# Routing stage of a fused transformer kernel: the token norm of half 0 taken tile by tile, the rotation constants in one product, fillers on TensorE in set-up, and one weight load on another queue

### Which function is being tuned?

```python
# L0: every sample has its own expert (Wi: 128x512, Wo: 512x128)
h = gelu(einsum('bsh,bhi->bsi', x, Wi[idx]) + bi[idx][:, None, :])
r = einsum('bsi,bih->bsh', h, Wo[idx]) + bo[idx][:, None, :] + x
x = layernorm(r) * gamma[idx][:, None, :] + beta[idx][:, None, :]
# L1: columns in groups of four, turned by theta and phi of the sample
x = stack([x0*ct + x1*st, -x0*st + x1*ct, x2*cp + x3*sp, -x2*sp + x3*cp], -1)
# L2: layer norm, norm over the 32 rows of a sample, a style from the subject, top 2 of 8 experts
h = layernorm(x) * ln_g + ln_b
h_norm = (h - h.mean(1)) * rsqrt(h.var(1) + 1e-08)
hyp = relu(subj_emb[subject] @ hyp_w1 + hyp_b1) @ hyp_w2 + hyp_b2
g, b = split(relu(hyp @ sty_w1 + sty_b1) @ sty_w2 + sty_b2, 2)
h = h_norm * (softplus(g) + 1e-08)[:, None, :] + b[:, None, :]
gates, chosen = top_k(softmax(h @ router_w), 2)        # gates divided by their sum
x = x + sum_over_chosen(gate * (relu(h @ exp_w1 + exp_b1) @ exp_w2 + exp_b2))
# L3: adaptive layer norm from the time step, 16-head attention with bias and mask, feed-forward
x = x + attention(layernorm(x) * (1 + scale) + shift) @ Wo + bo
x = x + gelu2((layernorm(x) * g2 + beta2) @ W1 + b1) @ W2 + b2
```

### What does the change do?

ScalarE issues tile 0's four down-weight loads on its own queue at the start. All rotation constants come from one product of a 32x128 pattern (`strip`) with the constants set apart by tile (`rot_by_tile`). VectorE makes the one-hot rows and the split table ahead of the angles, and TensorE does the gamma and beta products of tiles 0 to 3 and eleven products whose results nobody reads (`keep_busy`) among the small set-up products. The token norm of half 0 is done for each tile by itself, under L0 of the following tiles; the last step, scale and shift, moves from VectorE (two passes of 512 columns) to ScalarE (one activation per sample). Half 1 keeps its pass over 512 columns. The orders of all engines around it change accordingly.

```diff
-        of_sample = place("of_sample", [B, N])
+        strip = place("strip", [B, J, S])
+        tile_of = place("tile_of", [B, T])
+        strip_of = place("strip_of", [B, J])
+        rot_by_tile = place("rot_by_tile", [B, T, 8])
...
+        GB_BANK = (2, 3, 6, 7)
...
-            experts = []
             for j in range(J):
-                experts.append(sp.value_load(ids[0:1, j:j + 1], min_val=0, max_val=E - 1) * F)
-                l0_wi(j, experts[j])
+                l0_wi(j, sp.value_load(ids[0:1, j:j + 1], min_val=0, max_val=E - 1) * F)
             sp.wait_ge(words_ready, 1)
+            experts = None
             for t in range(T):
                 last = experts
                 if t + 1 < T:
@@ -379,8 +383,9 @@
                         l0_wi((t + 1) * J + j, experts[j])
                 if t >= TSLOTS:
                     sp.wait_ge(o_done, t + 1 - TSLOTS)
-                for j in range(J):
-                    l0_wo(t * J + j, last[j])
+                if t:
+                    for j in range(J):
+                        l0_wo(t * J + j, last[j])
...
-            def token_norm(hv):
-
-                pool.wait_ge(svar_ready, hv + 1)
+            def token_norm_tile(t):
+
+                pool.wait_ge(svar_ready, t + 1)
+                own = slice(t * J, (t + 1) * J)
+                power(sums[:, 2, own], sums[:, 1, own], 1e-8, srstd_ready, token_veps[:, own])
+
+            def token_norm():
+
+                pool.wait_ge(svar_ready, 5)
                 power(sums[:, 2, :], sums[:, 1, :], 1e-8, srstd_ready, token_veps)
...
-            for t in range(5):
+            for t in range(4):
                 row_norm(t)
                 turned_norm(t)
-            token_norm(0)
+                if t:
+                    token_norm_tile(t - 1)
+            row_norm(4)
+            token_norm_tile(3)
+            turned_norm(4)
...
+            act.wait_ge(d_ids, 16)
+            for b in range(J):
+                e = act.value_load(ids[0:1, b:b + 1], min_val=0, max_val=E - 1)
+                act.dma_start(l0_w[:, b, F:2 * F], wo_d[:, bass.ds(e * F, F)]).then_inc(d_wo[0], 16)
...
-            def layer_scale(hv):
-                act.wait_ge(nt_done, 4 * hv + 4)
-                if hv:
-                    act.wait_ge(hf_ready, 1)
-                act.activation(cen[:, :], bank[NT_BANK[hv]][:, :], ACT.Identity,
+            def layer_scale_tile(t):
+                act.wait_ge(nt_done, t + 1)
+                own = slice(t * P, (t + 1) * P)
+                act.activation(cen[:, own], bank[NT_BANK[0]][:, own], ACT.Identity,
                                scale=col("ln_g"), bias=col("ln_b")).then_inc(h_ready, 1)
 
-            def squares(hv):
-                act.wait_ge(cen_ready, hv + 1)
+            def squares_tile(t):
+                act.wait_ge(cen_ready, t + 1)
+                own = slice(t * P, (t + 1) * P)
+                act.activation(sq[:, own], cen[:, own], ACT.Square).then_inc(sq_ready, 1)
+
+            def affine_tile(t):
+
+                act.wait_ge(scale_ready, t + 1)
+                for b in range(t * J, (t + 1) * J):
+                    w = slice(b * S, (b + 1) * S)
+                    ins = act.activation(hf[:, w], cen[:, w], ACT.Identity, scale=sums[:, 2, b:b + 1], bias=affine[:, 1, b:b + 1])
+                ins.then_inc(hf_ready, 1)
...
-            gelu(0)
             gamma_beta(0)
             gamma_beta(1)
             style_hidden()
+            gelu(0)
             gelu(1)
+            h_copy(0)
             gamma_beta(2)
-            gamma_beta(3)
-            h_copy(0)
+            softplus()
             gelu(2)
             h_copy(1)
-            softplus()
-            for t in range(2, 5):
-                gelu(t + 1)
-                h_copy(t)
-            layer_scale(0)
+            layer_scale_tile(0)
+            squares_tile(0)
+            gelu(3)
+            h_copy(2)
+            affine_tile(0)
+            layer_scale_tile(1)
+            squares_tile(1)
+            gamma_beta(3)
+            gelu(4)
+            h_copy(3)
+            affine_tile(1)
+            layer_scale_tile(2)
+            squares_tile(2)
+            gelu(5)
+            h_copy(4)
+            affine_tile(2)
+            layer_scale_tile(3)
+            squares_tile(3)
             gelu(6)
-            squares(0)
+            affine_tile(3)
             h_copy(5)
+            rows_out(0)
             gelu(7)
             h_copy(6)
             fresh_rows()
-            rows_out(0)
             h_copy(7)
             router_exp(0)
             time_embedding()
-            layer_scale(1)
-            squares(1)
+            layer_scale()
+            squares()
...
-            dve.tensor_scalar(subj[:, :], ids_f[0:B, B:2 * B], small("sample_row", B), None,
-                              ALU.is_equal).then_inc(subj_ready, 1)
             link(dve.tensor_tensor(digits[:, :], ids_f[:, 0:B], small("digit"), ALU.mult))
             link(dve.tensor_reduce(words_f[:, :], digits[:, :].rearrange("p (t j) -> p t j", j=J), AX.X, ALU.add))
             dve.tensor_copy(words[:, :], words_f[:, :]).then_inc(words_ready, 1)
+            dve.tensor_scalar(subj[:, :], ids_f[0:B, B:2 * B], small("sample_row", B), None,
+                              ALU.is_equal).then_inc(subj_ready, 1)
+            lookup = ident[0:B, 0:B].rearrange("b (t j) -> b t j", j=J)
+            dve.tensor_reduce(tile_of[:, :], lookup, AX.X, ALU.add)
+            link(dve.tensor_reduce(strip_of[:, :], ident[0:B, 0:B].rearrange("b (t j) -> b j t", j=J), AX.X, ALU.add))
+            dve.tensor_copy(strip[:, :, :], strip_of[:, :].unsqueeze(2).broadcast_to([B, J, S]))
+            dve.tensor_scalar(by_sample(onehot[:, :]), per_sample(ids_f[0:K2, 0:B]), small("expert_row", K2), None,
+                              ALU.is_equal).then_inc(onehot_ready, 1)
+            dve.wait_ge(table_hi_ready, 1)
+            dve.tensor_tensor(table[LO:K2, :], table_raw[LO:K2, :], table[LO:K2, :].bitcast(F32),
+                              ALU.subtract).then_inc(table_ready, 1)
...
+            link(dve.tensor_scalar(rot_row[:, 6:8], sin_cos[:, :, 0], -1.0, None, ALU.mult))
+            dve.tensor_tensor(rot_by_tile[:, :, :], rot_row[:, :].unsqueeze(1).broadcast_to([B, T, 8]),
+                              tile_of[:, :].unsqueeze(2).broadcast_to([B, T, 8]), ALU.mult).then_inc(rot_row_ready, 1)
...
+            def center_tile(t):
+
+                h, own = by_sample(cen[:, t * P:(t + 1) * P]), slice(t * J, (t + 1) * J)
+                dve.wait_ge(h_ready, t + 1)
+                link(dve.tensor_reduce(sums[:, 0, own], h, AX.X, ALU.add))
+                dve.scalar_tensor_tensor(h, per_sample(sums[:, 0, own]), -1.0 / S, h, ALU.mult, ALU.add).then_inc(cen_ready, 1)
+
+            def token_variance_tile(t):
+
+                own = slice(t * J, (t + 1) * J)
+                dve.wait_ge(sq_ready, t + 1)
+                link(dve.tensor_reduce(sums[:, 1, own], by_sample(sq[:, t * P:(t + 1) * P]), AX.X, ALU.add))
+                dve.tensor_scalar(sums[:, 1, own], sums[:, 1, own], 1.0 / S, None, ALU.mult).then_inc(svar_ready, 1)
+
+            def scales_tile(t):
+
+                own = slice(t * J, (t + 1) * J)
+                dve.wait_ge(srstd_ready, t + 1)
+                dve.tensor_tensor(sums[:, 2, own], sums[:, 2, own], affine[:, 0, own], ALU.mult).then_inc(scale_ready, 1)
...
             for t in range(4):
                 residual(t)
                 residual_scale(t)
+                if t == 2:
+                    scale_rows()
+                if t >= 2:
+                    scales_tile(t - 2)
+                if t:
+                    center_tile(t - 1)
                 residual_norm(t)
                 rotate(t)
+                if t:
+                    token_variance_tile(t - 1)
                 rotate_norm(t)
             residual(4)
             residual_scale(4)
-            center(0)
+            scales_tile(2)
+            center_tile(3)
             residual_norm(4)
+            token_variance_tile(3)
             rotate(4)
-            scale_rows()
-            token_variance(0)
+            scales_tile(3)
+            rotate_norm(4)
             residual(5)
             residual_scale(5)
-            rotate_norm(4)
-            affine_rows(0)
+            choose_first(0)
+            choose_second(0)
             residual_norm(5)
             rotate(5)
-            choose_first(0)
-            choose_second(0)
+            count_blocks(0)
+            rotate_norm(5)
             residual(6)
             residual_scale(6)
-            count_blocks(0)
-            residual_norm(6)
             places(0)
             experts_in(0)
+            residual_norm(6)
             rotate(6)
+            experts_out(0)
+            rotate_norm(6)
             residual(7)
             residual_scale(7)
-            rotate_norm(5)
-            experts_out(0)
             residual_norm(7)
-            rotate_norm(6)
```

(142 more changed lines are left out.)

### What did one profiled run look like?

The page is one execution under the profiler, slowest core; times in us unless marked ns, Lnnn a source line. Parts: engine busy times, 40 slices in busy tenths (PEclk is TensorE's granted clock), DMA queues, the critical chain, the costliest instruction groups (busy, mean ns, idle before and its releaser), DMA issues.

```text
span 237.1 us, 4847 instructions
## 1 busy us (share of the span) xinstructions
PE 176.4 (74%) x1578; PEld 143.7 (61%) x1578; DVE 111.0 (47%) x364; ACT 112.9 (48%) x303; POOL 117.6 (50%) x151
## 2 busy tenths in 40 slices
PE   0599997786951008999999895799670499379995
PEld 0356554444741008999899894898560379256784
DVE  1911265585663503334400629741079787863150
ACT  2733093141700203585755665189942265944442
POOL 4000122337248820488777898999856435521120
PEclk9999999999765555999999999799996558956999
DMA  5999999995007989366889938940121000000011
GB/s 197 314 345 377 388 403 403 402 416 207 1 17 223 387 272 415 110 198 214 253 225 305 388 130 262 330 157 22 36 70 42 0 4 0 3 0 3 0 46 47
DMA packets 26923, 45.10 MB, mean 190 GB/s; under 512 B 3210, under 2 KB 9482, under 8 KB 26642
## 3 DMA queue, kind: packets, MB, share of 16 engines
q1 hardware_dynamic: 25282, 40.77, 49.7%
q0 software_dynamic: 1472, 3.03, 3.5%
q10 hardware_dynamic: 144, 0.99, 1.0%
HBM read 40.24 MB, written 4.54 MB: 189 GB/s over the span
## 4 chain that ended last, share of the span: by engine, by line
PE 40%; DVE 17%; POOL 12%; ACT 11%; issue 10%; DMA 8%; SPq 0%; DVEq 0%; ACTq 0%; POOLq 0%
PE bank L1342 36%; POOL y_rows L495 3%; POOL xg_rows L483 3%; ACT hid L699 3%; POOL rstd L457 2%; DMA xg_rows<-hfx,place_u 2%; ACT vb L736 2%; ACT kx L725 2%; DVE rows_tm L1182 2%; DMA early<-in_early 2%; DMA y_rows<-eo,back_u 2%; POOL sums L457 1%; DMA xg<-xg_rows 1%; DVE sc L1210 1%; DVE x_t L1203 1%
## 5 line engine op out<-in xcount | busy, mean ns | idle before, releaser
L699 ACT ACTIVATE hid<-bank,b_col 128x128 f32<-128x128 f32 x120 | 34.2, 369 | 25.1 <-PE bank L1342 24.3
L495 POOL DMA_INDIRECT y_rows<-eo,back_u x30 | 29.7, 990 | 21.6 <-ACT eo L708 14.8
L1342 PE MATMUL bank<-l_w,hid 128*128 128x128 f32 x240 | 33.5, 284 | 6.8 <-DVE eo L1176 4.0
L1342 PE MATMUL bank<-xg_t,l_w 128*128 128x128 f32 x240 | 34.0, 289 | 1.4 <-ACT xg_t L688 1.4
L1342 PEld LDWEIGHTS bank<-l_w,hid 128*128 128x128 f32 x240 | 30.0, 196 | 8.1 <-issue 4.1
L1342 PEld LDWEIGHTS bank<-xg_t,l_w 128*128 128x128 f32 x240 | 30.9, 203 | 2.3 <-ACT xg_t L688 2.0
L456 POOL TENSOR_SCALAR veps<-stat 128x1 f32<-128x1 f32 x16 | 3.6, 224 | 42.3 <-DVE stat L933 28.8
L483 POOL DMA_INDIRECT xg_rows<-hfx,place_u x16 | 16.2, 1014 | 8.4 <-issue 8.4
L652 ACT ACTIVATE gel<-bank 128x512 f32<-128x512 f32 x8 | 4.8, 597 | 22.7 <-PE bank L1342 22.6
L456 POOL TENSOR_SCALAR veps_l<-stat 128x1 f32<-128x1 f32 x16 | 3.5, 221 | 22.3 <-DVE stat L1242 20.1
L1493 PE MATMUL bank<-early,xg 128*128 128x128 f32 x30 | 5.3, 304 | 11.0 <-DMA xg<-xg_rows 11.0
(11 more groups left out here) (220 smaller groups left out, 395.6 us busy)
## 6 DMA issues: line engine op xcount, KB each, us to landing
l_w<-in_w SPq DMA_DIRECT2D x60, 256.0 KB, 3.7
l_w<-in_wi SPq DMA_DIRECT2D x32, 256.0 KB, 4.8
l_w<-in_wo SPq DMA_DIRECT2D x32, 256.0 KB, 5.3
bias<-in_fside SPq DMA_DIRECT2D x1, 2048.0 KB, 9.6
xg<-xg_rows SPq DMA_DIRECT2D x2, 709.5 KB, 6.1
late<-in_late SPq DMA_DIRECT2D x1, 1026.0 KB, 8.9
yk<-y_rows SPq DMA_DIRECT2D x8, 128.0 KB, 2.4
xg_rows<-xg ACTq DMA_DIRECT2D x1, 967.5 KB, 3.7
```

Source lines behind the costliest of these rows:

```text
L495: pool.indirect_dma_start(y_d[hv][:, :], bass.IndirectOffsetOnAxis(ap=back_u[:, hv, k:k + 1], axis=0), eo[:, g % EO, :], None).then_inc(d_ ...
L699: act.activation(hid[:, g % HID, w], bank[HID_BANK[g % 2]][:, w], ACT.Relu, bias=b1_col[:, hv, c, k:k + 1]).then_inc(relu_ready, 1)
L1342: return pe.matmul(out, lhsT, rhs, start=start, stop=stop)
```

### What were the times without the change?

| | |
|---|---|
| time, median of 3 runs | 240.32 us (239.51 to 241.01) |
| the profiled execution's own time | 238.86 us |
| its span in the trace | 237.1 us |
| busy: PE, DVE, ACT, POOL | 176.4, 111.0, 112.9, 117.6 us |
| chain that ended last: PE, DVE, POOL, ACT, issue, DMA | 40%, 17%, 12%, 11%, 10%, 8% |
| TensorE's granted clock, mean | 0.87 |

### What did the forecast say?

It took a chain through several engines, with every later stage waiting for half 0, as the bound. Set-up 2 us and tail 5.5 us gained, loop 3.5 us lost: 4 us gained, 236.3 us, between 231.5 and 241.0.

### Faster or slower?

Slower: a run takes 4.7% more time than it did.

The changed kernel took 251.07 us as the median of 4 runs (250.86 to 253.29), against 240.66 us before: a ratio of 1.047 (95% interval 1.039 to 1.055), slower. The profiled execution took 253.29 us with a span of 251.4 us, 14.3 us more than before's 237.1. Disturbed executions are left out of every ratio here, so a ratio can differ a little from that of two medians.

The account below looks back on a forecast made before the run.

Parts of the forecast that it names:

- the price in the loop: Token norm inside the tile loop, engines in order: 0.8 us more for each of four to five tiles, 3.5 us lost.
- the gain in the tail: Half 0's last turn to the logits, 10.65 us: only the last tile's share stays, about 5 us; gain 5.5 us.
- The first step: Half 0's chain through several engines: what is saved before the first scatter at 68.03 us reaches the end almost one for one.
- Set-up: Start of the kernel: faster TensorE worth up to 4 us, products ahead of tile 0's up products cost about 2; net 2 earlier.
- first term: Set-up: fillers and fewer rotation products may bring TensorE's fast rate forward over tiles 0 and 1, up to 4 us; net 2.
- Routing and scatters: After the logits: the routing, the eight scatters and the 2.88 us gather keep their length.
- The named way to a slower end: In-order coupling in the tile loop: at 2 us more per tile, 9 us lost against 7.5 gained, ending near 242 us.

Follow-up runs that it names:

- the first fillers: The changed kernel with unread products on TensorE ahead of the down products of tiles 1 (14), 3, 4 and 5 (8 each): 247.21 us, ratio to before 1.035.

### Why was the prediction wrong?

It forecast 236.3 us with 231.5 to 241.0; measured were 251.07 us. The direction was wrong. The main cause of the outcome is that TensorE's granted clock fell: the change made TensorE wait for ScalarE in three places, 2.6 to 3.8 us each, and from 30 to 80 us most of its products ran at the 1.2 GHz level. With those waits kept and only filled by products that nobody reads, the kernel took 240.84 us instead of 251.07; so 9.5 (by the ratios, 1.047 and 1.007) to 10.2 us (by the medians) of the 10.4 us lost hang on the clock. The prediction had no term for this. But even with the clock held the 4 us it forecast did not come: the price in the loop and the gain in the tail, both terms of its sum, failed too.

Where the time went, by the start of VectorE's statistics for tiles 0 and 4 and of the last scatter in four traces (us). The third kernel is the changed one with 52 unread products in TensorE's waits. In the last, ScalarE does the softplus earlier and each tile's scale-and-shift later, and 16 unread products fill the one long wait that is left, ahead of tile 5:

| stretch | before | changed | changed, waits filled | both moves, last wait filled |
|---|---|---|---|---|
| start to tile 0's statistics | 27.62 | 25.97 | 23.34 | 24.20 |
| tile 0 to tile 4 | 19.68 | 29.53 | 25.89 | 19.98 |
| tile 4 to the last scatter | 33.00 | 38.55 | 32.07 | 31.39 |
| last scatter starts | 80.30 | 94.05 | 81.30 | 75.57 |

Point by point:

- The first step, that what happens ahead of the scatters reaches the end almost one for one, held: the last scatter came 13.75 us later and the span was 14.3 us longer; in the last kernel of the table 4.7 us earlier and 4.6 us shorter.
- Set-up, forecast 2 us earlier (up to 4 from the faster rate, 2 lost to the products put ahead): near in size, 1.65 us in the changed kernel's trace, but partly by luck. Tile 0's up products came 4.84 us later (16.82 against 11.98). What paid for it was mainly the rotation, 0.68 us instead of twice 1.87; of the faster rate only tile 0's down products had any, 1.08 instead of 1.94 us. The start also differs between executions: the filled kernel, whose program is the same up to there, has 23.34 us, with tile 1's up products already fast. So of the 12.75 us between the last scatters of these two traces 2.63 are not the fillers' work. The 10.12 left fit the 10.2 between the medians.
- The price in the loop, forecast 0.8 us per tile: this term failed first. A tile took 7.4 us instead of 4.9 (29.53 and 19.68 over four), 2.5 us more. Filling the waits gave back 3.6 of the 9.9 us; the other 6.2, 1.6 per tile, are the waits themselves. The forecast saw ScalarE's four scale-and-shift activations between VectorE's scales and its centring (1.33 us; it reckoned 1.2). It did not follow that ScalarE's gelu and copy for later tiles queue behind the same hand-overs, nor that the softplus, with its three table loads of 1.28 us, had moved ahead of tile 1's copy, for which TensorE waited 3.77 us. With the softplus moved up behind tile 0's gelu this wait was gone. With the softplus early the kernel took 247.13 us, with each tile's scale-and-shift behind the next tiles' gelu and copy 245.85, with both 240.07.
- The clock: the prediction had no term for it behind a wait, although its first term was just that clock. It counted the fast rate as something the fillers would bring once. What came after each long wait shows otherwise: behind 3.77 us the granted clock was 0.53 for the stretch of 30 to 40 us, and behind 2.62 and 3.03 us it was 0.50 from 50 to 80 us. The Trainium skill, "TensorE: Matmul & The Clock Gate", Part 1: The HAM clock gate, says that "the default state is throttled, and activity releases the throttle"; the fall of the granted clock behind each idle stretch agrees.
- The tail, forecast 5.5 us shorter from half 0's last turn to the logits: measured 10.4 against 10.65 us, nothing. The norm of the last tile was done 7.65 us after the turn, with VectorE and ScalarE working through tile 4's statistics and tile 2's scale-and-shift first; then tile 5's copy and its slow down products stood ahead of the logits on TensorE. With the waits filled it was still 9.4 us: this term failed by the order of the engines' programs, and the clock is the smaller part.
- Routing and scatters, forecast to keep their length: from the logits to the last scatter they took 28.3 instead of 22.2 us. L0 products of tiles 6 and 7 now stand among the router's on TensorE, at half rate. In the same program with its waits filled they took 22.6 us; so this loss is the clock's. The gather kept its length, 2.83 against 2.88 us.
- The named way to a slower end, in-order coupling at 2 us more per tile and 242 us, came near for what coupling alone does: with the waits filled a tile took 1.6 us more and the kernel 240.84 us. In the changed kernel it was 2.5 us per tile, and the clock took the rest of the time to 251.07.

With the softplus early, the scale-and-shift late and 16 fillers ahead of tile 5, the same change took 234.35 us, 0.975 of before (0.968 to 0.982). That this is close to the 236.3 forecast is partly luck: in its trace set-up came 3.4 us earlier, the loop cost 0.3 us in all instead of 3.5, the tail gave 2.8 instead of 5.5, and from the logits to the last scatter took 1.2 longer. Two things stay open. The kernel before was not run with such fillers, though its granted clock fell too (0.69 in 60 to 70 us, with tile 6's down products at 1.60 us); since the moves without fillers only reach before's time (1.003), it isn't shown that the 2.5% belong to the token norm's new place. And with both moves and tile 6's down products behind the block base, without fillers, the runs lay between 235.4 and 241.2 us; the trace puts this order at 2 us or less.

### What carries over to other kernels?

When work is moved under a loop, follow each engine's program one instruction past the moved one: what stood behind it now waits for another engine's hand-over. Put a function that needs a table load where ScalarE is idle, not ahead of a copy that TensorE needs. And look at what TensorE's clock does behind a wait, and price the wait by that too: here the slow products behind one wait of 3.65 us cost 5.7 us, and 16 unread products in that wait gave them back.

### What did the runs show of the hardware?

The granted clock of the profile and the durations disagree in set-up. The clock read 1.00 in 10 to 20 us in all nine traces, while tile 0's up products took 1.64 to 1.94 us; 1.94 us is what up products took in the changed kernel's trace at 56.49 us, in a stretch marked 0.50. Like products became fast between 18 and 36 us, and not at one time: in the changed kernel's trace tile 1's up products still took 1.93 us at 21.01, in the trace with the first fillers, the same program up to there, 1.07 us at 19.89:

```profile
16.82 1.93 PE L1422 MATMUL bank<-l_w,x_t 128*32 128x512 f32 x8
21.01 1.93 PE L1422 MATMUL bank<-l_w,x_t 128*32 128x512 f32 x8
```

```profile
19.89 1.07 PE L1422 MATMUL bank<-l_w,x_t 128*32 128x512 f32 x8
```

With the softplus early they became fast latest, in a stretch of 30 to 40 us that reads 1.00 throughout: down products took 1.94 us at 32.01 and 1.08 us at 37.95. Where TensorE had run fast before, reading and durations agree (0.50 with 1.94 us, 1.00 with 1.08). So the durations of like products are the surer sign of the level; that the long ones of set-up are the slow clock is read from their equal length, and no run tested it.
